# Expert stage of a four-layer fused kernel: layer 1 two steps ahead through three PSUM banks, one bank for row transposes

**Profile.** How to read it: one execution, slowest core, us unless ns; L and a number is a source line. 1 busy time by engine, 2 the same in 40 slices (tenths; PEclk the granted TensorE clock), 3 DMA queues, 4 the chain that set the end, 5 groups by cost and what they waited for, 6 DMA issues and landing times. The chain is left out here.

```text
span 3396.8 us, 48136 instructions
## 1 busy us (share of the span) xinstructions
PE 2960.5 (87%) x16548; PEld 2458.2 (72%) x16548; DVE 1718.4 (51%) x3102; ACT 936.1 (28%) x1533; POOL 591.9 (17%) x719
## 2 busy tenths in 40 slices
PE   6999866679989976799999999999999999999930
PEld 5777634468875644689788898898897888988930
DVE  4555477736663756543533534525435335345239
ACT  2333227653332312221312312213213123122100
POOL 1111025410002311111111011111111110111125
PEclk9999888889997978899999999999999999999975
DMA  4000012442220124321322312313213123123145
GB/s 153 2 3 3 1 16 25 49 53 25 25 52 9 55 89 166 97 69 29 97 41 40 104 26 64 83 31 83 67 28 98 40 42 103 28 66 81 28 133 185
DMA packets 286234, 203.08 MB, mean 60 GB/s; under 512 B 151040, under 2 KB 219504, under 8 KB 286064
## 3 DMA queue, kind: packets, MB, share of 16 engines
q1 hardware_dynamic: 262032, 146.97, 16.3%
q0 software_dynamic: 18400, 43.53, 7.3%
q10 hardware_dynamic: 5632, 10.28, 0.9%
HBM read 145.66 MB, written 55.05 MB: 59 GB/s over the span
## 5 line engine op out<-in xcount | busy, mean ns | idle before, releaser
L1746 PE MATMUL e_p_h<-e_rows_h,e_w_h 128*128 128x384 f32 (+1 forms) x1540 | 553.5, 359 | 1.5 <-DVE e_rows_l L1666 1.5
L1748 PE MATMUL e_p_h<-e_rows_h,e_w_l 128*128 128x384 f32 (+1 forms) x1540 | 546.4, 355 | 0.0
L1747 PE MATMUL e_p_h<-e_rows_l,e_w_h 128*128 128x384 f32 (+1 forms) x1540 | 545.6, 354 | 0.0
L1763 PE MATMUL e_p_y<-e_w_h,e_hid_h 128*128 128x512 f32 x1280 | 504.4, 394 | 35.3 <-DVE e_hid_l L1679 35.3
L1677 DVE CAST e_hid_h<-e_hid 128x384 fp32r<-128x384 f32 (+1 forms) x384 | 149.2, 389 | 744.3 <-ACT e_hid L1641 717.7
L1765 PE MATMUL e_p_y<-e_w_h,e_hid_l 128*128 128x512 f32 x1280 | 508.6, 397 | 0.0
L1764 PE MATMUL e_p_y<-e_w_l,e_hid_h 128*128 128x512 f32 x1280 | 507.8, 397 | 0.0
L1641 ACT ACTIVATE e_hid<-e_p_h,e_b 128x384 f32<-128x384 f32 (+1 forms) x384 | 237.1, 618 | 964.2 <-PE e_p_h L1748 964.1
L1560 POOL TENSOR_TENSOR e_pool_gap<-ones 128x1 f32<-128x1 f32 x192 | 41.0, 213 | 1590.0 <-DVE e_y L1697 907.5
L1746 PEld LDWEIGHTS e_p_h<-e_rows_h,e_w_h 128*128 128x128 f32 x1540 | 291.2, 189 | 31.0 <-issue 1.9
L1747 PEld LDWEIGHTS e_p_h<-e_rows_l,e_w_h 128*128 128x128 f32 x1540 | 290.1, 188 | 28.3
(11 more groups left out here) (299 smaller groups left out, 4330.8 us busy)
## 6 DMA issues: line engine op xcount, KB each, us to landing
e_w_raw<-in_L_ffn_fc_w SPq DMA_DIRECT2D x520, 64.0 KB, 1.9
e_w_raw<-in_L_ffn_fc_w SPq DMA_DIRECT2D x130, 256.0 KB
x_resident<-in_x SPq DMA_DIRECT2D x8, 1024.0 KB, 5.2
f_w<-in_L_ffn_W SPq DMA_DIRECT2D x32, 256.0 KB, 4.9
s_w<-in_L_ffn_W SPq DMA_DIRECT2D x32, 256.0 KB, 4.5
x_rows<-x_resident SPq DMA_DIRECT2D x8, 1024.0 KB, 4.3
normed_rows<-r_xn SPq DMA_DIRECT2D x8, 1024.0 KB, 4.4
sum_rows<-r_xn SPq DMA_DIRECT2D x8, 1024.0 KB, 6.6
```

Source lines behind the costliest of these rows:

```text
L1746: mm(o, hi, rows_h[:, b, cols], start=b == 0, stop=False)
L1747: mm(o, hi, rows_l[:, b, cols], start=False, stop=False)
L1748: last = mm(o, lo, rows_h[:, b, cols], start=False, stop=b == DC - 1)
L1763: mm(o, hid_h[:, c % 2, cols], w2_h[:, c, :], start=c == 0, stop=False)
```

**Starting point.**

- median of 3 runs: 3397.8 us (3393.74 to 3401.49)
- span of the profiled execution: 3396.8 us
- TensorE busy: 2960.5 us (87%)
- VectorE busy: 1718.4 us (51%)
- ScalarE busy: 936.1 us (28%)
- layer 1 matmuls, first to last start: 1396.5 to 3256.3 us
- layer 2 matmuls, first to last start: 1403.6 to 3258.6 us
- layer 1 matmuls of one line: 1540 (385 layer 1s of 4)

**Task.**

```python
disp = buf[:E * C].reshape(E, C, D)          # E 8 experts, C 1280 slots, D 512
h = jax.nn.silu(jnp.einsum('ecd,ehd->ech', disp, fc1_w) + fc1_b[:, None, :])   # H 2048
y = jnp.einsum('ech,ehd->ecd', h, fc2_w) + fc2_b[:, None, :]
combined = jnp.sum(gates[..., None] * ybuf[pos], axis=1)
```

**Patch.** Layer 1 runs LOOK = 2 steps ahead of layer 2, through three banks of p_h. The row transposes have one bank of p_tr, so each waits until VectorE has split the tile before it. Weight chunks are split three ahead: three before the loop, and chunks 0, 1 and 2 of the next expert in steps 6, 9 and 12 of the last block. Before the loop two layer 1s are computed, and the last two steps of an expert issue layer 1 of the first two steps of the next one.

```diff
--- before.py
+++ after.py
@@ -1484,9 +1484,10 @@
     assert sum(n for _, n in BLOCKS) == SLOT_TILES
     LAST = len(BLOCKS) - 1
     STEPS = len(BLOCKS) * HC
-    AHEAD = 2
+    AHEAD = 3
+    LOOK = 2
     TURN = 5
-    SPLIT_NEXT = (9, 12)
+    SPLIT_NEXT = (6, 9, 12)
     with ExitStack() as cx:
         sb = lambda n, s, d=F32: cx.enter_context(nc.sbuf_tensor("e_" + n, s, d))
         ps = lambda n, s: cx.enter_context(nc.psum_tensor("e_" + n, s, F32))
@@ -1502,7 +1503,7 @@
         weight = sb("weight", [P, SLOT_TILES])
         index, index_y = sb("index", [P, SLOT_TILES], I32), sb("index_y", [P, SLOT_TILES], I32)
         pool_gap = sb("pool_gap", [P, 32])
-        p_tr, p_h, p_y = ps("p_tr", [P, 2, 512]), ps("p_h", [P, 2, 512]), ps("p_y", [P, 4, 512])
+        p_tr, p_h, p_y = ps("p_tr", [P, 512]), ps("p_h", [P, LOOK + 1, 512]), ps("p_y", [P, 4, 512])
         s_w1, s_w2 = [sem("w1_0"), sem("w1_1")], [sem("w2_0"), sem("w2_1")]
         s_tr, s_hi, s_split = sem("w1_transposed"), sem("w_high"), sem("w_split")
         s_b1, s_b1t, s_b1a, s_b1e, s_b2 = sem("b1_loaded"), sem("b1_transposed"), sem("b1_all"), sem("b1_expert"), sem("b2")
@@ -1545,8 +1546,8 @@
                         sp.wait_ge(s_yb, SLOT_TILES * e)
                         sp.dma_start(b2[:], a["L1_ffn_fc2_b"][bass.ds(e, 1), :].rearrange("o d -> (o d)").partition_broadcast(P)
                                      ).then_inc(s_b2, 16)
-            sp.wait_ge(s_split, HC * E)
             for c in range(AHEAD):
+                sp.wait_ge(s_split, HC * E + (c - 1 if c >= 2 else 0))
                 load(c, c % 2)
 
         @block.gpsimd
@@ -1620,10 +1621,10 @@
             def rows(e, n):
                 act.wait_ge(s_rt, SLOT_TILES * e + n + 1)
                 col = n % SLOT_TILES * P
-                copy(rows_h[:, :, col:col + P], p_tr[:, n % 2, :].rearrange("p (b s) -> p b s", b=DC), s_rh)
+                copy(rows_h[:, :, col:col + P], p_tr[:].rearrange("p (b s) -> p b s", b=DC), s_rh)
 
             act.wait_ge(s_b1t, 1)
-            copy(b1_all[:], p_tr[:, 0, 0:E * HC], s_b1a)
+            copy(b1_all[:], p_tr[:, 0:E * HC], s_b1a)
             act.wait_ge(s_b1a, 1)
             for c in range(AHEAD):
                 weights(0, c)
@@ -1638,7 +1639,7 @@
                         n = STEPS * e + HC * blk + c
                         act.wait_ge(s_l1, n + 1)
                         act.wait_ge(s_hl, n)
-                        nc.scalar.activation(hid[:, 0:tiles * P], p_h[:, c % 2, 0:tiles * P], ACT.Silu,
+                        nc.scalar.activation(hid[:, 0:tiles * P], p_h[:, (HC * blk + c) % (LOOK + 1), 0:tiles * P], ACT.Silu,
                                              bias=b1[:, c:c + 1]).then_inc(s_silu, 1)
                         if (chunk := split_at(blk, c)) is not None:
                             weights(e, chunk)
@@ -1663,7 +1664,7 @@
             def rows(e, n):
                 v.wait_ge(s_rh, SLOT_TILES * e + n + 1)
                 col = n % SLOT_TILES * P
-                nc.vector.tensor_tensor(rows_l[:, :, col:col + P], p_tr[:, n % 2, :].rearrange("p (b s) -> p b s", b=DC),
+                nc.vector.tensor_tensor(rows_l[:, :, col:col + P], p_tr[:].rearrange("p (b s) -> p b s", b=DC),
                                         rows_h[:, :, col:col + P].bitcast(F32), ALU.subtract).then_inc(s_rl, 1)
 
             def hidden(e, blk, c):
@@ -1723,11 +1724,11 @@
             def rows(e, n):
                 m = SLOT_TILES * e + n
                 pe.wait_ge(s_got[n % 2], 16 * (SLOT_TILES // 2 * e + n // 2 + 1))
-                if n >= 2:
-                    pe.wait_ge(s_rl, m - 1)
+                if n >= 1:
+                    pe.wait_ge(s_rl, m)
                 cols = got[:, n % 2, :].rearrange("s (p b) -> s b p", b=DC)
                 for b in range(DC):
-                    last = nc.tensor.transpose(p_tr[:, n % 2, b * P:(b + 1) * P], cols[:, b], k.ident[:])
+                    last = nc.tensor.transpose(p_tr[:, b * P:(b + 1) * P], cols[:, b], k.ident[:])
                 last.then_inc(s_rt, 1)
 
             def layer1(e, blk, c):
@@ -1738,9 +1739,9 @@
                     pe.wait_ge(s_split, HC * e + c + 1)
                 if c == 0:
                     pe.wait_ge(s_rl, SLOT_TILES * e + first + tiles)
-                if not isinstance(n, int) or n >= 2:
-                    pe.wait_ge(s_silu, n - 1)
-                o = p_h[:, c % 2, 0:tiles * P]
+                if not isinstance(n, int):
+                    pe.wait_ge(s_silu, n - LOOK)
+                o = p_h[:, (HC * blk + c) % (LOOK + 1), 0:tiles * P]
                 for b in range(DC):
                     hi, lo = w1_h[:, c, b, :], w1_l[:, c, b, :]
                     mm(o, hi, rows_h[:, b, cols], start=b == 0, stop=False)
@@ -1766,20 +1767,17 @@
                 last.then_inc(s_l2, 1)
 
             pe.wait_ge(s_b1, 16)
-            nc.tensor.transpose(p_tr[:, 0, 0:E * HC], b1_n[:], k.ident[:]).then_inc(s_b1t, 1)
+            nc.tensor.transpose(p_tr[:, 0:E * HC], b1_n[:], k.ident[:]).then_inc(s_b1t, 1)
             pe.wait_ge(s_b1a, 1)
             for n in range(BLOCKS[0][1]):
                 rows(0, n)
-            layer1(0, 0, 0)
+            for c in range(LOOK):
+                layer1(0, 0, c)
             with pe.Fori(0, E) as e:
                 for blk in range(len(BLOCKS)):
                     for c in range(HC):
-                        if c + 1 < HC:
-                            layer1(e, blk, c + 1)
-                        elif blk < LAST:
-                            layer1(e, blk + 1, 0)
-                        else:
-                            layer1(e + 1, 0, 0)
+                        over, at = divmod(HC * blk + c + LOOK, STEPS)
+                        layer1(e + over, at // HC, at % HC)
                         layer2(e, blk, c)
                         if (t := turned(blk, c)) is not None:
                             rows(e, t)
```

**Predicted.** The prediction took TensorE to bound the kernel in the expert stage. Its terms, 0 + 8 + 2.7, about 10.5 us on top of the time before, gave 3408 us, between 3401 and 3415 us.

**Effect.** Change in run time: +0.25%.

| | before | after |
|---|---|---|
| median of 20 runs | 3397.99 us (3381.77 to 3404.4) | 3406.09 us (3401.71 to 3409.21) |
| ratio | | 1.0025, 95% interval 1.0018 to 1.0032 |
| span of the profiled execution | 3396.8 us | 3403.2 us |
| matmuls of each layer 1 line | 1540 | 1544 |

The account below looks back on a forecast made before the run.

Parts of the forecast that it names:

- The seven waits between experts: Expert stage, where one expert gives way to the next: TensorE's seven stops, 35.3 us in all, would stay.
- Nothing to take away inside an expert: Inside an expert: TensorE runs without a gap, so no wait is there to be taken away.
- one transpose bank is enough: Block 0 steps: the single bank should be free in time, with 5.4 us steps and splits within about 2 us.
- A third weight chunk split before the first row tile: Start of the expert stage: VectorE's extra split adds 3.6 us, and up to 1.1 us for the chunk's transfer.
- the start term of 8 us: Start of the expert stage: extra chunk and single row-tile bank together make layer 1 start some 8 us later.
- One bank for the first row tiles: Start of the expert stage: row tiles wait for one another, 2.35 us each, about 3 us more than before.
- One more layer 1 that nobody uses: End of the expert stage: layer 1 for an expert that doesn't exist, ahead of the last layer 2, adds 2.7 us.
- the edges as 0: Changes from one expert to the next: the deeper look-ahead was counted as changing the time there by 0.
- the sum of 10.5 us: Whole kernel: 0 for the waits between experts, 8 at the start and 2.7 at the end, about 10.5 us slower.

**Why the prediction was right, and which of its terms were off.**

**The main cause.** The change made the kernel slower by 8.1 us (3397.99 to 3406.09 us) because it lengthened the start of the expert stage, while the waits that a deeper look-ahead was to remove are not set by how early layer 1 runs. From the router's table copy to the first layer 1 it takes 27.5 us instead of 20.7 us. With four banks for the first row tiles and the third weight chunk behind them, all else as changed, it took 19.9 us and the kernel 3400.2 us: 5.9 of the 8.1 us were gone, and what is left can't be told from before (ratio 0.9999, 0.9984 to 1.0015).

**The seven waits between experts, of the new expert's first layer 2 for its split hidden values, stay.** Right. VectorE takes the results of the last block out of the banks (1.9 us), weights them (1.3 us), stands about 3 us at its loop's edge and only then splits the hidden values of step 0, before and after the change: 7.64 and 7.63 us from the first result to layer 2. That this order is the cause was shown by changing it. With those hidden values split before the results (and free to start one layer 2 earlier), layer 2 no longer waited and the kernel took 3398.0 us, but layer 1 of step 3 waited for weights from behind the same edge (15.3 us in seven). With a fourth chunk of weights ready as well, no wait for VectorE was left at the edges and the kernel took 3375.1 us, 31 us less than with the change alone.

**Nothing to take away inside an expert, and one transpose bank is enough.** Right: with layer 1 one step ahead again, and everything else as changed, no new wait of TensorE appeared inside an expert, and the single bank cost no wait in the loop in either. The reason given, a split within about 2 us of the transposes, was read too low for the kernel before, where the split of a row tile in the loop ended 1.4 to 3.4 us after them; in the changed kernel it was 1.4 to 1.9 us, and the next tile came at least 2.6 us after that.

**A third weight chunk split before the first row tile, 3.6 us and up to 1.1 us for its transfer.** The split took 3.6 us, as predicted; the transfer was there in time and cost nothing. This is where the start term of 8 us was mis-sized: it measured 6.8 us.

**One bank for the first row tiles, about 3 us more.** Right: 8.65 us from the first row tile's split at 1395.10 to layer 1, where it was 5.5 us (1390.99 to 1396.51), so 3.1 us more. This part and the third chunk were undone together, so their shares are read from the trace and were not measured apart. The step from tile to tile is 2.6 us rather than the 2.35 us taken.

**One more layer 1 that nobody uses, 2.7 us.** The work is there, 2.73 us ahead of the last layer 2 and 1544 matmuls a line for 1540. But the sum took it as net and the edges as 0, and the stretch from the first layer 1 to the last matmul grew by only 0.2 us (1862.5 to 1862.7). So about 2.5 us were given back, which the forecast did not have. Nearly all of it lies right behind the first layer 2 of each expert: the 48 matmuls that follow its start took 91.5 us over the seven edges before and 89.4 us after, and 11.2 and 10.9 us in the first expert, 2.4 us together. At the high clock such 48 take 10.9 us, so this is time at the lower clock; by the records, 69 matmuls behind the edges showed 0.55 us or more before and 61 after. It goes with the two steps ahead: with layer 1 one step ahead and all else as changed the 48 took 91.8 us over the edges and the stretch was 0.3 us shorter, not 2.7; with two steps ahead and the start put back they took 89.4 us. In the changed kernel TensorE's idle time at an edge comes in two pieces (1.2 to 1.8 and 2.8 to 3.7 us), not in one of 4.9 to 5.3 us as before, which may be the reason; that was not tried, and each figure is of one execution.

So the sum of 10.5 us was 8 + 2.7 + 0, and the profiles show 6.8 + 2.7 - 2.5 = 7.0 us in the stage. The mechanism was right; the start was put about 1.2 us too high, and what the edges give back at nothing. That the predicted 3408 us and the measured 3406.09 us lie closer together than these two misses, 3.7 us, is in part luck: the medians differ by 8.1 us, not by 7.0.

**What to carry to other kernels.**

Before a producer is run further ahead, look at what the waiting engine waits for last: here the intermediate result lay ready for 12.6 us, and the engine in between was busy with the end of the last expert and with its loop's edge. Reorder that engine first, and look at its next piece of work too, since the wait moves there (here from hidden values to weights, 35.3 to 15.3 us) until everything that is needed for a few steps has been made before the edge. Here the deeper look-ahead was paid at the ends: prologue work ahead of the first useful instruction, and buffers taken from a part that was pipelined only at the start.

**What the runs showed of the hardware.**

- VectorE shows a gap with no releaser at each of its seven loop edges, 2.9 to 3.4 us, in all six kernels: before the hidden values of step 0 or 1 in five of them, before the weight transpose in the one where that is the first work behind the edge. It stays with the edge and not with an instruction. The Trainium skill ("Runtime: NRT & Kernel Launch", Instruction fetch mechanics) says that a taken branch whose target is outside the window of pages held makes the sequencer fetch that page before it goes on. The traces agree with that in place; no run here varied the length of the loop.
- TensorE shows a hole of 0.7 to 2.0 us inside a layer 1 at each edge, only where layer 1 runs two steps ahead. It comes after four matmuls of that layer 1 in the changed kernel and after six in the kernel with the start put back, which has three fewer waits of TensorE before the loop. That would fit a boundary in the instruction stream that moves with what stands ahead of it; this is argued and was not tried. It cost nothing where TensorE had to wait for VectorE anyway (8.15 us across an edge, and 8.16 without it); in the fastest kernel it is the only wait left at the edges, 12.4 us in all.
- A wait of TensorE costs more than itself: behind the wait of 5.32 us at 1868.10 the granted clock was 0.50, its lower level of 1.2 GHz, for the next 5 us. With the wait for VectorE gone the stretch lost 30.7 us against the changed kernel, more than the change in idle time, 33.3 to 12.4 us: the 48 matmuls behind the start of each edge's first layer 2 alone fell from 89.4 to 76.4 us over the seven edges.
- Stages whose code is the same ended up to 6.6 us apart between the profiled executions (the router's last copy at 1376.07 to 1382.64 us). For effects of a few microseconds the distance between two instructions of the trace is a better measure than one span.
